# Attention over the memory computed unit by unit inside the block loop of the dense 4-bit feed-forward stage

**Trace summary.** The page is one execution under the profiler, slowest core; times in us unless marked ns, Lnnn a source line. Parts: engine busy times, 40 slices in busy tenths (PEclk is TensorE's granted clock), DMA queues, the critical chain, the costliest instruction groups (busy, mean ns, idle before and its releaser), DMA issues. The chain is left out here.

```text
span 4388.9 us, 76482 instructions
## 1 busy us (share of the span) xinstructions
PE 3856.2 (88%) x26248; PEld 3265.7 (74%) x26248; DVE 2624.5 (60%) x6005; ACT 1997.4 (46%) x5211; POOL 901.4 (21%) x743
## 2 busy tenths in 40 slices
PE   6776999999898876999999999799989998887791
PEld 5555888889776765788888888688878886666671
DVE  7887999999576336555555555444433334666533
ACT  6885666666323433444434443333333333775140
POOL 1113323233001331000000000122223332001245
PEclk9997999999998997999999999899999998998695
DMA  2001000000001013111111111422232221002244
GB/s 71 18 12 46 1 0 0 0 0 1 27 22 46 0 51 140 46 40 40 40 37 35 40 40 39 115 70 68 66 105 73 72 74 43 13 14 67 73 135 130
DMA packets 148634, 209.45 MB, mean 48 GB/s; under 512 B 20576, under 2 KB 87424, under 8 KB 147968
## 3 DMA queue, kind: packets, MB, share of 16 engines
q1 hardware_dynamic: 141488, 187.14, 13.9%
q0 software_dynamic: 6864, 18.75, 1.5%
HBM read 178.18 MB, written 27.66 MB: 47 GB/s over the span
## 5 line engine op out<-in xcount | busy, mean ns | idle before, releaser
L1241 ACT ACTIVATE peer_tab<-peer_sims 128x128 f32<-128x128 f32 x1024 | 305.7, 394 | 0.0
L1248 POOL TENSOR_TENSOR peer_tab<-peer_sims 128x2048 f32<-128x2048 f32 x64 | 247.2, 3882 | 276.8 <-ACT peer_sims L1225 248.4
L1296 DVE SCALAR_TENSOR_TENSOR peer_tab<-peer_tab,peer_th 128x2048 f32<-128x2048 f32 x128 | 298.4, 2374 | 2.6 <-ACT peer_tab L1241 2.3
L1313 PE MATMUL bank<-ident,peer_tab 128*128 128x128 f32 x2048 | 247.8, 275 | 23.7 <-DVE peer_tab L1296 23.7
L1313 PEld LDWEIGHTS bank<-ident,peer_tab 128*128 128x128 f32 x2048 | 234.5, 142 | 37.1 <-DVE peer_tab L1296 24.6
L1363 PE MATMUL bank<-peer_wd,peer_hh 128*128 128x256 f32 x1024 | 246.4, 384 | 2.5 <-DVE peer_hh L1354 2.5
L1336 PE MATMUL bank<-peer_hT,peer_wg 128*128 128x256 f32 x1024 | 244.4, 382 | 0.0
L651 DVE TENSOR_TENSOR moe2a_b<-moe2a_a,moe2a_spread 128x512 f32<-128x512 f32 x104 | 78.4, 754 | 235.9 <-ACT moe2a_a L625 232.7
L1336 PEld LDWEIGHTS bank<-peer_hT,peer_wg 128*128 128x128 f32 x1024 | 196.2, 192 | 26.6
L1363 PEld LDWEIGHTS bank<-peer_wd,peer_hh 128*128 128x128 f32 x1024 | 185.2, 190 | 30.7 <-DVE peer_hh L1354 7.5
L651 DVE TENSOR_TENSOR moe2b_b<-moe2b_a,moe2b_spread 128x512 f32<-128x512 f32 x96 | 68.0, 708 | 233.1 <-ACT moe2b_a L625 232.7
(11 more groups left out here) (503 smaller groups left out, 10996.3 us busy)
## 6 DMA issues: line engine op xcount, KB each, us to landing
mha_wo<-mha_wo SPq DMA_DIRECT2D x128, 256.0 KB, 2.6
moe2b_spread<-moe_shares SPq DMA_DIRECT2D x48, 256.0 KB, 3.1
moe2a_spread<-moe_shares SPq DMA_DIRECT2D x40, 256.0 KB, 3.5
m_y_rows<-moe_y SPq DMA_DIRECT2D x79, 128.0 KB, 1.7
att_ctxT<-in_ctxT_dram SPq DMA_DIRECT2D x32, 256.0 KB, 2.6
lin_ctxT<-in_ctxT_dram SPq DMA_DIRECT2D x16, 256.0 KB, 2.6
mem_ctxT<-in_ctxT_dram SPq DMA_DIRECT2D x16, 256.0 KB, 2.6
mem_ctx<-in_ctx_dram SPq DMA_DIRECT2D x16, 256.0 KB, 2.9
```

The lines of the kernel that those rows point to most:

```text
L1241: i = nc.scalar.activation(tab[g][h][:, b * P:(b + 1) * P], sims[:, g, 1, h, :], ACT.Identity, bias=sims[:, g, 0, h, b:b + 1])
L1248: nc.gpsimd.tensor_tensor(out=tab[g][h][:].rearrange("p (a b) -> p a b", b=P), in0=sims[:, g, 1, h, :].unsqueeze(1).broadcast_to([P, NB, P ...
L1296: nc.vector.scalar_tensor_tensor(out=tab[g][h][:], in0=tab[g][h][:], scalar=th[:, g, h:h + 1], in1=tab[g][h][:], op0=ALU.is_ge, op1=ALU.mu ...
L1313: i = nc.tensor.matmul(TB[n % 2][:, j * P:(j + 1) * P], tab[g][h][:, blk * P:(blk + 1) * P], core.ident[:], start=(j == 0 and h == 0), sto ...
```

**Old kernel.**

| | before |
|---|---|
| median of 3 runs | 4386.55 us (4381.77 to 4388.78) |
| profiled execution, its own time | 4390.64 us |
| its span | 4388.9 us |
| mean granted TensorE clock | 0.943 |
| PE busy | 3856.2 us (88%) |
| DVE busy | 2624.5 us (60%) |
| ACT busy | 1997.4 us (46%) |
| POOL busy | 901.4 us (21%) |

**Computes.**

```python
# the dense 4-bit feed-forward (H = 1024, rank-16 additions to both weights)
x = x + ffn(layernorm(x))          # relu(h @ up.T + b_up) @ down.T + b_down
# the attention over the memory (per batch of 64 tokens)
h = layernorm(x)
s = h @ ctx.T * 256 ** -0.5        # 64 x 64 per batch
s = where(keep, s, -inf); p = softmax(s) * (any row kept)
x = x + p @ ctx
```

**Patch.** The stage of the memory attention goes. Its functions move into `memory_units`, and `ffn_stage` calls them in fixed slots (tile t, block j). In tile t the units 2(t-1) and 2(t-1)+1 are computed, which is the tile that was finished last; units 14 and 15 follow after the loop. The tile loop of this stage is written out in place of a hardware loop. The memory's inputs use the space of the quantized weights once those are unpacked, and `a_wo` goes through two buffers with eight stores in place of one.

```diff
-def memory_attention_stage(core, ahead=None, wo_rows=None):
+def memory_units(core, st, inputs, scaled, x_ready, wo_rows):
-    BUFS = 4
+    BUFS = 2
-    FB, SB, TB, YB = bank[0], bank[1], bank[2], bank[3]
+    FB, SB, TB, YB = bank[2], bank[3], bank[4], bank[4]
     def stats_dve(dve, t):
...
+        dve.wait_ge(x_ready, t // 2 + 1)
     def transpose_pe(pe, t):
...
+            pe.wait_ge(y_used, t)
+    def slot_pe(pe, t, j):
+        n, late = 2 * (t - 1), 2 * (t - 1) - 1
+        if j == 1 and exists(late):
+            transpose_pe(pe, late)
+        if j == 2 and exists(late):
+            readout_pe(pe, late)
+        if j == 4 and exists(n):
+            input_pe(pe, n)
+        if j == 5 and exists(n):
+            scores_pe(pe, n)
+            input_pe(pe, n + 1)
+        if j == 6 and exists(n):
+            transpose_pe(pe, n)
+        if j == 7 and exists(n):
+            scores_pe(pe, n + 1)
+            readout_pe(pe, n)
+    def slot_act(act, t, j):
+        n, late = 2 * (t - 1), 2 * (t - 1) - 1
+        if j == 0 and exists(late):
+            exp_act(act, late)
+        if j == 1 and exists(late):
+            transposed_act(act, late)
+        if j == 3 and t < NHD // 2:
+            round_out_act(act, t)
+        if j == 4 and exists(n):
+            input_act(act, n)
+        if j == 5 and exists(n):
+            exp_act(act, n)
+            input_act(act, n + 1)
+        if j == 6 and exists(n):
+            transposed_act(act, n)
+    def slot_dve(dve, t, j):
+        n, late = 2 * (t - 1), 2 * (t - 1) - 1
+        if j == 0 and exists(late):
+            normalize_dve(dve, late)
+        if j == 1 and exists(n):
+            stats_dve(dve, n)
+        if j == 2 and exists(n):
+            rows_dve(dve, n)
+        if j == 2 and exists(late):
+            residual_dve(dve, late)
+        if j == 3 and exists(n):
+            stats_dve(dve, n + 1)
+        if j == 4 and exists(n):
+            rows_dve(dve, n + 1)
+        if j == 5 and exists(n):
+            max_dve(dve, n)
+            normalize_dve(dve, n)
+        if j == 7 and exists(n):
+            max_dve(dve, n + 1)
+            residual_dve(dve, n)
+    def slot_pool(pool, t, j):
+        n = 2 * (t - 1)
+        if j == 1 and exists(n):
+            norm_pool(pool, n)
+        if j == 3 and exists(n):
+            norm_pool(pool, n + 1)
+        if j == 4 and t < NHD // 2:
+            low_out_pool(pool, t)
...
 def ffn_stage(...):
             projected(G[j % 2][:], wgs, par, j).then_inc(g_ready, 1)
+            if units is not None:
+                units.slot_pe(pe, t, j)
...
         def all_tiles(eng, tile):
+            if units is not None:
+                for t in range(NT):
+                    tile(t, t % 2)
+                return
...
+        LAST_UNITS = [(t, j) for t in (NT, NT + 1) for j in range(NB)] if units is not None else []
...
                     block_dve(dve, t, par, j)
                     if j == 0 and not is_first(t):
                         residual_dve(dve, t - 1)
+                    if units is not None and j == 0:
+                        units.slot_dve(dve, t, j)
                     if not early and not is_last_tile(t):
                         front_dve(dve, t + 1, 1 - par, j)
+                    if units is not None and j:
+                        units.slot_dve(dve, t, j)
+                    if units is not None and is_first(t) and j == 6:
+                        units.mask_dve(dve)
...
                         front_pool(pool, t + 1, j)
+                    if units is not None:
+                        units.slot_pool(pool, t, j)
+            for t, j in LAST_UNITS:
+                units.slot_pool(pool, t, j)
...
-            ffn_stage(core, "ffn4", "relu", "ln", blocks=8, inputs=inputs, inputs_loaded=2 in stages)
+            ffn_stage(core, "ffn4", "relu", "ln", blocks=8, inputs=inputs, inputs_loaded=2 in stages, ahead=attention_inputs, wo_rows=wo_rows)
...
-            memory_attention_stage(core, *((attention_inputs, wo_rows) if 5 in stages else ()))
```

More of the change, by code:

```diff
@@ L175, in load_sp, with sb, sem, round_out_act @@
             sp.dma_start(out, in_).then_inc(self.down_in, 16)
-def ffn_stage(core, name, kind, front_kind, blocks, top_k=0, first=0, store=False, inputs=None, inputs_loaded=False, shares_out=None, shares_in=None):
+class Units:
+    pass
+def memory_units(core, st, inputs, scaled, x_ready, wo_rows):
+    nc, args, bank, x = core.nc, core.args, core.bank, core.x
+    u = Units()
+    def sb(name, shape, dt=FP32):
+        return st.sb("mem_" + name, shape, dt)
+    def sem(name):
+        return st.sem("mem_" + name)
+    BUFS = 2
+    raw_ctx, raw_pos = inputs.gq[:].bitcast(FP32), inputs.gs
+    ctxT = [raw_ctx[:, i, 0:C * UNIT].rearrange("p (c t) -> p c t", t=UNIT) for i in range(BUFS)]
+    ctx = [raw_ctx[:, i, C * UNIT:C * UNIT + GU * D].rearrange("p (g d) -> p g d", d=D) for i in range(BUFS)]
+    keep = sb("keep", [P, NG, S], U8)
+    pos, valid = raw_pos[:].rearrange("p c (g k) -> p (c g) k", k=S), sb("valid", [P, NG])
+    xn = sb("xn", [P, GU, D])
+    stats, mv = sb("stats", [P, GU, 6]), sb("mv", [P, GU, 2])
+    ve, rstd = sb("ve", [P, GU]), sb("rstd", [P, GU])
+    hT = sb("hT", [P, C, UNIT])
+    pr = sb("pr", [P, GU, S])
+    nmax, rsum = sb("nmax", [P, GU]), sb("rsum", [P, GU])
+    pbd = sb("pbd", [P, GU, P])
+    pT = sb("pT", [P, UNIT])
+    weights_in, passed = sem("weights_in"), sem("passed")
+    ctx_in = [sem(f"ctx_in{i}") for i in range(BUFS)]
+    var_ready, rstd_ready, xn_ready, zeroed = sem("var_ready"), sem("rstd_ready"), sem("xn_ready"), sem("zeroed")
+    masks_made = sem("masks_made")
+    hT_filled, hT_ready, scored, s_read, m_ready, e_ready = (sem(n) for n in ("hT_filled", "hT_ready", "scored", "s_read", "m_ready", "e_ready"))
+    p_ready, pT_filled, pT_ready, y_ready, y_used = (sem(n) for n in ("p_ready", "pT_filled", "pT_ready", "y_ready", "y_used"))
+    norm_chain, soft_chain = Chain(sem("norm_chain"), 2), Chain(sem("soft_chain"), 3)
+    NHD = 16
+    wo_raw = [inputs.dq[:].bitcast(FP32)[:, 2 * i:2 * i + 2, :] for i in range(2)]
+    wo_parts = [inputs.ds[:].bitcast(FP32R)[:, 4 * i:4 * i + 4, :].rearrange("p (n k) d -> p n k d", k=2) for i in range(2)]
+    wo_in, wo_stored = ([sem(f"wo_{n}{i}") for i in range(2)] for n in ("in", "stored"))
+    wo_hi, wo_lo = sem("wo_hi"), sem("wo_lo")
+    def round_out_act(act, n):
+        act.wait_ge(wo_in[n % 2], 16 * (n // 2 + 1))
+        if n >= 2:
+            act.wait_ge(wo_stored[n % 2], 16 * (n // 2))
+        nc.scalar.activation(wo_parts[n % 2][:, :, 0, :], wo_raw[n % 2], ACT.Copy).then_inc(wo_hi, 1)
+    def low_out_pool(pool, n):
+        pool.wait_ge(wo_hi, n + 1)
+        nc.gpsimd.tensor_tensor(out=wo_parts[n % 2][:, :, 1, :], in0=wo_raw[n % 2], in1=wo_parts[n % 2][:, :, 0, :],
+                                op=ALU.subtract).then_inc(wo_lo, 1)
+    def load_out_sp(sp, n):
+        if n >= 2:
+            sp.wait_ge(wo_lo, n - 1)
+        sp.dma_start(wo_raw[n % 2], args["a_wo"].rearrange("(n p) d -> p n d", p=P)[:, 2 * n:2 * n + 2, :]).then_inc(wo_in[n % 2], 16)
+    def store_out_sp(sp, n):
+        sp.wait_ge(wo_lo, n + 1)
+        sp.dma_start(wo_rows[:, n * 4 * D:(n + 1) * 4 * D], wo_parts[n % 2].rearrange("p n k d -> p (n k d)").bitcast(FP32)).then_inc(wo_stored[n % 2], 16)
+    FB, SB, TB, YB = bank[2], bank[3], bank[4], bank[4]
+    def group_x(t, g):
+        return x[:, bass.ds(t * (GU * D) + g * D, D)]
+    def stats_dve(dve, t):
+        norm_chain.begin(t)
+        if t:
+            dve.wait_ge(xn_ready, t)
+            dve.sem_inc(passed, 1)
+        dve.wait_ge(x_ready, t // 2 + 1)
+        for g in range(GU):
+            i = nc.vector.bn_stats(stats[:, g, :], group_x(t, g))
+        i.then_inc(norm_chain.sem, 1)
+        dve.wait_ge(norm_chain.sem, norm_chain.next())
+        dve.sem_inc(passed, 1)
+        for g in range(GU):
+            i = nc.vector.bn_aggr(mv[:, g, :], stats[:, g, :])
+        i.then_inc(norm_chain.sem, 1)
+        dve.wait_ge(norm_chain.sem, norm_chain.next())
+        nc.vector.tensor_scalar(ve[:], mv[:, :, 1], LN_EPS, None, ALU.add).then_inc(var_ready, 1)
+        norm_chain.end()
+    def rows_dve(dve, t):
+        dve.wait_ge(rstd_ready, t + 1)
+        if some(t):
+            dve.wait_ge(hT_filled, t)
+        for g in range(GU):
+            i = nc.vector.tensor_scalar(xn[:, g, :], group_x(t, g), mv[:, g, 0:1], rstd[:, g:g + 1], ALU.subtract, ALU.mult)
+        i.then_inc(xn_ready, 1)
+    def norm_pool(pool, t):
+        pool.wait_ge(var_ready, t + 1)
+        nc.gpsimd.tensor_tensor(out=rstd[:], in0=ve[:], in1=core.neghalf[:, 0:GU], op=ALU.pow).then_inc(rstd_ready, 1)
+    def input_pe(pe, t):
+        pe.wait_ge(xn_ready, t + 1)
+        if some(t):
+            pe.wait_ge(hT_ready, t)
+        for c in range(C):
+            for g in range(GU):
```

(134 more changed lines are left out.)

213 lines of the change are left out of this document (removed).

**Forecast.** The prediction took PE as the feed-forward loop's limit, with DVE, ACT and DMA work hidden under it. Its terms, -90 + 36 + 28 + 12 - 6 = -20 us, gave 4366 us, range 4340 to 4388.

**After the run.** Change in run time: -0.37%.

| | before | after |
|---|---|---|
| median | 4385.87 us (7 runs) | 4369.22 us (7 runs, 4365.21 to 4371.9) |
| ratio to before, 95% interval | | 0.9963 [0.9951, 0.9975] |
| span of the profiled execution | 4388.9 us | 4368.8 us |

What follows compares the result with a forecast made beforehand.

Steps and rivals of the forecast that it cites:

- About 90 us go, 28 us of tail come: Last feed-forward matmul to self-attention: about 90 us vanish, boundary included; two units after the loop, residual and boundary add some 28.
- 2.6 us of TensorE per unit at full clock, 36 us in the loop: Feed-forward loop: each memory unit adds 2.6 us of PE work at full clock; fourteen units add 36 us.
- GpSimd, in order, must wait for a unit's variance, 12 us in all: Second slot of each later tile: in-order GpSimd waits for DVE's variance, losing 1 to 3 us a tile, 12 us in all.
- Give back 6 us for holes filled: Feed-forward loop: filling holes in PE's work gives back 6 us.
- way to the slower side: GpSimd's wait stops PE in two slots per tile, 6 us together, adding 30 us: 4396 us; slower by over 0.2%: 0.17.

**Why the prediction was right, and the step of it that failed.**

The forecast was 4366 us by a sum of five terms; the measured time is 4369.22 us. The whole moved the way that was forecast and for the reason given. That it came within 4 us is partly luck: two terms were each about 4 us too large and one had the wrong sign.

- **The main cause, shown.** The memory attention stage was a stretch of its own in which vector, scalar and GpSimd work and a store set the pace (80 us for 16 units, 5 us each, with TensorE's clock at 0.73). Spread through the feed-forward loop, where TensorE was busy 86% of the time, each of 14 units costs 3.1 us, not much more than the 2.4 us of TensorE's own work for it. The way from the end of the loop to self-attention shrank by 63.5 us, the loop grew by 43.3 us, and self-attention starts 20.0 us earlier. With the units taken out of the loop again, in the merged stage, the kernel took 4418.5 us, 49 us more. So it is the interleaving, not the boundary that went, that earns the gain; the 49 us themselves may overstate it, as that kernel had two memory buffers, where the old stage had four, and ran most of its units at half clock.
- **"About 90 us go, 28 us of tail come": right.** That is 62 us net, against 63.5 us in the traces. From the last low part of the loop to VectorE's first work in self-attention it was 92.0 us and is 26.4 us. The boundary's own part is small: VectorE's first work of self-attention comes 0.3 us after the last residual, where it had come 2.1 us after it while the store landed. 2.1 us are given back at once, in GpSimd's start of self-attention (below).
- **"2.6 us of TensorE per unit at full clock, 36 us in the loop": the mechanism right, the size 4 us too large.** With GpSimd's power of the unit (its variance to the power -0.5), and VectorE's softmax and TensorE's transposes of the late unit, placed so that TensorE's waits were back at the old level, a tile took 33.4 us against 28.4 us, 2.4 us a unit, and the loop 32.0 us more than before the change. (The late unit is the second of a pair; its softmax, transposes and readout fall into the next tile.) With the readout matmuls doubled, a tile took 0.84 us more: one of its two readouts was paid in full.
- **"GpSimd, in order, must wait for a unit's variance, 12 us in all": the mechanism right, the size some 4 us too large, though the trace of the changed kernel seemed to deny it.** There TensorE waits 6.0 us for GpSimd's low parts, less than the 9.4 us of before, and 15.7 us for the late unit's probabilities from VectorE. Yet moving only GpSimd's power by one slot brought a tile from 34.5 us to 32.9 us at full clock, and to 33.8 us where half clock stayed; the kernel took 4361.9 us, 7.3 us less. With the hole ahead of the transposes out of the way, the loop still took 6.5 to 8.7 us more than with all three steps placed anew: that is what the chain through VectorE and GpSimd costs, about 1 us a tile, the low end of the 1 to 3 us that was forecast. By the Trainium skill, "TensorE: Matmul & The Clock Gate", the section "Architectural detail: the array is 16× 32×32, not 1× 128×128", GpSimd is strictly first in, first out on each of its Q7 cores. The trace agrees: the low part of block 2 starts at 1539.23 us, right behind the power that starts at 1538.56 us.
- **"Give back 6 us for holes filled": the step that failed.** TensorE's idle time did not shrink: 4.1 us a tile, where it was 3.9 us. A new hole came, 2.5 us once a tile ahead of the late unit's transposes, mostly with 3.6 us of half clock behind it, which the prediction didn't foresee. In the tiles that hold the next tile's norm it cost no time of its own: filled with idle matmuls (4375.3 us), or with the transposes moved behind it (4366.8 us), the clock stayed at 1.00 and the tile stayed at 34.4 to 34.5 us, because VectorE's and GpSimd's chain ended at the same time in each case. In the last tile, which holds no such norm, the hole was 3.3 us and the half clock lasted until about 1641 us; there it did cost time, as the loop got 2.6 us shorter with the holes filled and 4.8 us with the transposes moved.

The loop's 43.3 us are thus 32.0 us, nearly all of it TensorE's work for 14 units, and 11.3 us that went when the three steps were placed anew: 6.5 to 8.7 us for the chain and 2.6 to 4.8 us for the hole and the half clock of the last tile. The prediction had 36 + 12 - 6 = 42 us: the first two terms some 4 us too large each, and in place of 6 us given back some 2.6 to 4.8 us more to pay. Its way to the slower side, six us a tile lost to GpSimd, did not come.

**What to carry to other kernels.**

A stage whose pace is set by vector work is worth spreading through a loop that TensorE fills; count for it what TensorE itself needs at full clock, and the bare chain of the last units. Place each small step of another engine where its input is already there: an in-order engine that waits early holds back the loop's own work behind it. When several waits stand in a row, the profile books the time on the first one; fill or move that one alone, and if the period of the loop doesn't change, the binding chain is another.

**What the runs showed of the hardware.**

- A hole of 2.5 us in TensorE's work, at a point where the loop was otherwise dense, was followed in most tiles of the changed kernel by some 3.6 us at half clock (256-column matmuls 0.21 us apart in place of 0.12 us); holes of 1.2 to 1.5 us, as before the change, were not. With ten matmuls put into the hole, or the hole gone, the granted clock was 1.00. Such a hole need not bring half clock: with the readouts doubled, the matmuls behind holes of 2.47 us at 1464.47 and 1499.78 us ran at full clock, and with GpSimd's power moved one slot a hole of 3.3 us in the last tile was followed by a clock of 1.00.
- Self-attention, whose code no kernel here touches, took 26 us longer with the readouts doubled ahead of it and 9 us longer with the hole filled: one of its tiles took 132.9 us (clock 0.96) and 129.6 us (0.99) against 126.5 us (1.00), with the same 914 matmuls in each. The clock is not all of it: TensorE was busy 4.5 and 1.8 us longer, and idle 2.0 and 1.4 us longer, in a stretch in which it waited for nothing that the profile shows (2.02 us ahead of 2103.01 us with the readouts doubled, half clock behind it). What holds it there is open. Times of such variants are better compared where the common part starts.
- GpSimd starts a stage by clearing the semaphores of the one before. With two stages merged it began its work in self-attention 4.2 us after VectorE, in place of 2.1 us. That the clears are what takes the time is read from the code, not tried. GpSimd's first instruction there, before and after the change, with VectorE's first at 1708.53 and 1686.39 us:

```profile
1710.59 0.97 POOL L2063 MEMSET mha_pT<- 128x1024 f32 x1 [16.92 <-issue]
```
```profile
1690.57 0.95 POOL L2394 MEMSET mha_pT<- 128x1024 f32 x1 [17.56 <-issue]
```
